# Moving the bias products of a graph layer's node stage behind the second lin product of a batch

### Which function is being tuned?

```python
def _layernorm(x, axis=-1, eps=1e-05):
    m = jnp.mean(x, axis=axis, keepdims=True)
    v = jnp.var(x, axis=axis, keepdims=True)
    return (x - m) / jnp.sqrt(v + eps)

def reference(x, src, dst, edge_attr_50, ...):
    h = jnp.maximum(_layernorm(x, axis=-1), 0.0)       # x: (100000, 128) f32
    W = jax.nn.relu(edge_attr_50 @ mlp_w1 + mlp_b1) @ mlp_w2 + mlp_b2
    messages = W * h[dst]                               # 25000 edges
    agg = jax.ops.segment_sum(messages, src, num_segments=h.shape[0])
    return x + ((h + agg) @ lin_w + lin_b)
```

### Which lines change?

In a batch, the closing bias products of quads 0 and 1 and the opening ones of quads 2 and 3 are issued together behind lin(b, 1). Before, each pair of quads had its own two behind lin(b, 0) and lin(b, 2). The lin product of quad 1 now opens its bank, and that of quad 2 now closes its own. The number of products is the same.

```diff
             def lin(b, q):
+                first_half = q < QUADS // 2
                 pe.wait_ge(relu_done[q], b + 1)
-                if q % 2 == 0 and (not isinstance(b, int) or b):
+                if first_half and (not isinstance(b, int) or b):
                     pe.wait_ge(added[q], b)
                 for k in range(QUAD):
                     last = nc.tensor.matmul(ps[:, QUADS + q, k * P:(k + 1) * P], hT[:, q, k * P:(k + 1) * P],
-                                            lw_sb[:, :], start=(q % 2 == 0 and k == 0), stop=(q % 2 == 1 and k == QUAD - 1),
+                                            lw_sb[:, :], start=(first_half and k == 0), stop=(not first_half and k == QUAD - 1),
                                             skip_group_check=True)
-                if q % 2 == 0:
-                    bias(b, q, False).then_inc(lin_done[q], 1)
-                    bias(b, q + 1, True)
-                else:
+                if q == QUADS // 2 - 1:
+                    for p in range(QUADS // 2):
+                        bias(b, p, False).then_inc(lin_done[p], 1)
+                    for p in range(QUADS // 2, QUADS):
+                        bias(b, p, True)
+                elif not first_half:
                     last.then_inc(lin_done[q], 1)
```

### Where does the old version spend its time?

One profiled execution on the slowest core, in us unless ns is written; L12 is line 12 of the kernel. 1 busy time (PEld: TensorE's weight loads), 2 busy tenths in 40 slices (PEclk: granted clock), 3 DMA queues, 4 the chain that ended last, 5 costly groups with the idle time before them and its releaser, 6 DMA issues.

```text
span 744.3 us, 14420 instructions
## 1 busy us (share of the span) xinstructions
PE 555.5 (75%) x3649; PEld 414.2 (56%) x3649; DVE 565.7 (76%) x2576; ACT 481.2 (65%) x1155; POOL 612.5 (82%) x651
## 2 busy tenths in 40 slices
PE   3999999999999999999999999999998200000000
PEld 2778887887888888888555565555566200000000
DVE  8999999999999999999899999999999200000000
ACT  5898899999999999998677777777776000000000
POOL 4888888888888888888388888888888888888883
PEclk9999999999999999999999999999999555555555
DMA  8799998999999998995466766666676444444432
GB/s 316 258 331 332 343 341 330 350 332 344 338 333 335 346 336 334 349 336 202 130 115 117 127 118 114 114 114 117 116 127 111 51 35 36 35 35 35 35 35 18
DMA packets 79306, 147.39 MB, mean 198 GB/s; under 512 B 9623, under 2 KB 60492, under 8 KB 66990
## 3 DMA queue, kind: packets, MB, share of 16 engines
q1 hardware_dynamic: 44574, 121.26, 46.3%
q0 software_dynamic: 34704, 25.85, 24.9%
HBM read 69.67 MB, written 77.40 MB: 198 GB/s over the span
## 4 chain that ended last, share of the span: by engine, by line
PE 47%; DVE 19%; POOL 18%; issue 10%; DMA 2%; ACT 1%; DVEq 1%; SPq 0%; POOLq 0%
PE ps L462 22%; POOL out_dram L398 18%; PE ps L447 14%; DVE eqs L941 8%; PE ps L453 7%; DVE stat L924 3%; PE ps L543 1%; DVE stat L835 1%; DVE xs L967 1%; PE ps L475 1%; PE ps L527 1%; DMA xs<-x_dram 1%; DMA out_dram<-xdst,sidx 1%; ACT hne L682 1%; DVE chain L798 1%
## 5 line engine op out<-in xcount | busy, mean ns | idle before, releaser
L398 POOL DMA_INDIRECT out_dram<-xdst,sidx x196 | 304.7, 1555 | 70.1 <-issue 54.9
L625 ACT ACTIVATE hn<-xs,chain 128x128 f32<-128x128 f32 x539 | 232.1, 487 | 2.3 <-DVE chain L822 2.3
L363 POOL DMA_INDIRECT xdst<-x_dram,dst_i x196 | 192.0, 979 | 33.1 <-issue 33.1
L462 PE MATMUL ps<-lw_sb,hT 128*128 128x128 f32 x1568 | 212.4, 279 | 0.0
L462 PEld LDWEIGHTS ps<-lw_sb,hT 128*128 128x128 f32 x1568 | 191.1, 192 | 4.2 <-issue 1.2
L835 DVE BATCH_NORM_STATS2 stat<-xs 128x6 f32<-128x128 f32 x776 | 176.9, 274 | 0.0
L830 DVE TENSOR_TENSOR xs<-ps,xs 128x512 f32<-128x512 f32 x196 | 134.1, 684 | 7.5 <-PE ps L453 2.1
L447 PE MATMUL ps<-ident,hn 128*128 128x128 f32 x784 | 126.7, 285 | 12.9 <-ACT hn L625 12.4
L357 POOL TENSOR_SCALAR hn<-xs,chain 128x128 f32<-128x128 f32 x245 | 110.4, 454 | 16.5 <-DVE chain L822 9.0
L447 PEld LDWEIGHTS ps<-ident,hn 128*128 128x128 f32 x784 | 85.3, 142 | 62.9 <-issue 51.8
L941 DVE SCALAR_TENSOR_TENSOR eqs<-ps,srcg,before 128x384 bf16<-128x384 f32 x196 | 117.0, 608 | 0.2 <-issue 0.2
(11 more groups left out here) (106 smaller groups left out, 514.9 us busy)
## 6 DMA issues: line engine op xcount, KB each, us to landing
xs<-x_dram SPq DMA_DIRECT2D x48, 1024.0 KB, 7.3
out_dram<-xs SPq DMA_DIRECT2D x48, 1024.0 KB, 5.2
y_dram<-xdst SPq DMA_DIRECT2D x49, 256.0 KB, 2.6
xs<-attr_t_dram SPq DMA_DIRECT2D x49, 100.0 KB
xdst<-x_dram,dst_i POOLq DMA_INDIRECT x196
out_dram<-xdst,sidx POOLq DMA_INDIRECT x196, 3.3
xs<-x_dram SPq DMA_DIRECT2D x2, 512.0 KB, 4.3
out_dram<-xs SPq DMA_DIRECT2D x4, 256.0 KB
```

Source lines behind the costliest of these rows:

```text
L363: nc.gpsimd.indirect_dma_start(xdst[:, t, :], None, x, bass.IndirectOffsetOnAxis(ap=dst_i[:, t:t + 1], axis=0)).then_inc(gathered_early if ...
L398: nc.gpsimd.indirect_dma_start(out, bass.IndirectOffsetOnAxis(ap=sidx[:, t:t + 1], axis=0), xdst[:, t, :], None, compute_op=ALU.add).then_ ...
L462: last = nc.tensor.matmul(ps[:, QUADS + q, k * P:(k + 1) * P], hT[:, q, k * P:(k + 1) * P], lw_sb[:, :], start=(q % 2 == 0 and k == 0), st ...
L625: last = nc.scalar.activation(hn[:, q, k, :], xs[:, s, t, :], ACT.Identity, bias=chain[:, s, 7, t:t + 1], scale=chain[:, s, 6, t:t + 1])
```

### What were the times without the change?

| | before |
|---|---|
| time, median of 3 runs | 745.98 us (745.18 to 747.73) |
| profiled execution: its time, its span | 746.06 us, 744.3 us |
| 20 to 340 us of the span (node stage), PE busy | 318.98 us |
| the same, DVE busy | 313.89 us |
| the same, ACT busy | 291.53 us |
| the same, POOL busy | 282.22 us |
| the same, granted TensorE clock | 1.00 |
| 460 to 600 us (edge stage), PE busy, granted clock | 113.65 us, 0.92 |
| 600 to 745 us (last scatters), PE busy, POOL busy | 1.27 us, 112.17 us |

### What did the forecast say?

The prediction took a ring through VectorE, ScalarE and TensorE without slack to bound each node-stage batch. An inserted turn (0.44 us) and lin (0.89) add 1.33 us, 62 us over some 47 batches: 746 + 62 = 808 us, range 792 to 820.

### What happened to the run time?

Slower: a run takes 8.7% more time than it did.

| | before | after |
|---|---|---|
| time, median | 746.0 us (745.18 to 747.73) | 810.34 us (809.77 to 811.85) |
| ratio to before, 95% interval | | 1.0866 (1.0852 to 1.088) |
| span of the profiled execution | 744.3 us | 810.1 us |
| granted TensorE clock, 20 to 340 us of the span | 1.00 | 1.00 |
| first and last start of ScalarE's root (48 batches) | 15.2, 342.9 us | 14.9, 408.5 us |

The change made the kernel 64 us slower. The whole of it lies in the node stage: its 47 intervals grew from 327.7 to 393.6 us, by 65.9 us, and the span grew by 65.8. (The medians are 64.3 us apart.)

The account below looks back on a forecast made before the run.

Parts of the forecast that it names:

- a ring through three engines: Node stage: VectorE's chain step, ScalarE's root and normalization, TensorE's turn, lin and bias, then VectorE's add bound each batch.
- the ring had no slack: Node stage: VectorE's add of quad 0 starts 0.1 us behind the end of the first bias, which releases it.
- the insertion costs 1.33 us per batch in full: Between lin(b, 0) and its bias: a turn of 0.44 us and a lin of 0.89 us add their lengths.
- The edge stage kept its length: Edge stage: claimed to keep its length, so the whole added time falls in the node stage.
- The sum of 62 us for 47 batches: Node stage: 1.33 us more per batch over some 47 batches, 62 us added to 746.
- TensorE's saving becomes idle time: TensorE, node stage: some 0.15 to 0.25 us saved per batch falls behind the ring's bias and becomes idle time.
- The granted clock stayed at 1.00: TensorE, node stage: busy for some 80% of the stage, with no fall of the clock expected.
- The way to 740 us: Add at 206.19 not held by bias; shorter TensorE batch gives 0.13 us for each of 48; faster by over 0.3%: 0.05.

### Why was the prediction right, and where its sum was off?

The cause of the 64 us is a ring through three engines that had no slack. VectorE's chain step that ends the variances of the next batch releases ScalarE's root; the last normalization of quad 2 stands behind it; TensorE's turn and lin follow; the closing bias product releases VectorE's add of quad 0; and behind that add, in order, stands the next chain step. The change put a turn (0.44 us) and a lin (0.89 us) between the lin of quad 0 and that product. From the start of the chain step to the start of the add it was 2.85 us and became 4.17. VectorE's adds waited 68.2 us in all for bias products. With this one product put back ahead of the turn, the other three still grouped, the kernel took 760.42 us. With it alone moved, in the kernel before, it took 822.68 us. And with the four products grouped as in the change but ScalarE's root moved behind the relu of quad 0, so that the ring no longer holds that first turn and lin, it took 759.48 us.

Point by point:

- That the ring had no slack was right. The prediction put 0.1 us between the first bias's end and the add, as it took half of a pair's 0.53 us for the first product. One product alone takes 0.32 us, so in the batch that it read that product ended at 206.15 us, and the add started 0.04 us behind it. The wait that appeared was 1.42 us, for 1.33 us inserted.
- That the insertion costs 1.33 us per batch in full was right: the stretch from chain step to add grew by 1.32 us. The edge stage kept its length: from the last root to the end of the span it was 401.4 us and is 401.6.
- The sum of 62 us for 47 batches was a little small. The batch grew by 1.40 us on average (6.97 to 8.37), the node stage by 65.9. The missing term is VectorE's own half of the ring, from the add of quad 0 to the next chain step, which the prediction took as fixed. In the batches read it was 4.12 us (206.19 to 210.31) and became 4.26 (201.92 to 206.18). The first two of the three small steps on the statistics now fall beside GpSimd's normalizations: from the first of the three to the third it is 0.61 us, where it was 0.28. Against that, the add of quad 1 comes 1.57 us behind the add before it, where it was 1.69, with its lin ending 0.04 us ahead of it, and the remaining steps lose 0.07 us. That the two partly cancelled was luck; the prediction weighed neither. With GpSimd's two normalizations of quad 3 replaced by a memset this half took 3.86 us and the kernel 793.27 us, 17 us less.
- That TensorE's saving becomes idle time was right: its busy time fell from 555.5 to 544.6 us, and the kernel was slower. The granted clock stayed at 1.00 in the node stage with TensorE busy for 257.24 of 320 us, 80%, as forecast.
- The way to 740 us, an add that isn't held by the bias, is refuted by the profile after: VectorE stood idle for 1.42 us ahead of that add, until the bias.
- What the prediction didn't see is a second ring, with some 0.2 us of slack in a batch of 6.97. It leads from the same root along TensorE's first three quads to the add of quad 2, which stands right ahead of the next chain step. Opening quads 2 and 3 early puts one more pair of bias products ahead of quad 2's lin, and makes TensorE's part of this ring 0.38 us longer (5.30 to 5.68 us). With quads 0 and 1 as before and only this done, the kernel took 762.01 us. In the change it is hidden behind the longer ring, so the forecast didn't suffer; a forecast of 750 us made later for the kernel with one product put back did, by 10 us.

The Trainium skill, Perfetto Trace Analysis, section "Identifying the Most-Contended Engine", says to optimize the engine of highest occupancy first, and to judge TensorE's headroom by MFU (the share of the peak arithmetic rate) or by the busy share of its weight loads and not by its matmuls. In the node stage before, TensorE's weight loads were busy for 258.52 of 320 us (81%) and VectorE for 313.89 (98%), so by that rule VectorE comes first; no run here made VectorE's work shorter in the kernel before. By its matmuls (318.98 us) TensorE looked fullest, and taking 10.9 us of work from it made the kernel 64 us slower. Neither share tells which release the ring waits for.

### What carries over to other kernels?

When two engines look full and hand work back and forth, look for the ring: start at one instruction, follow its releases through all engines until it comes back in the next batch, and sum both halves. An engine's total work says nothing of what an order costs; what counts is how much stands ahead of each release in an in-order queue. So a release that closes such a ring should be the first thing behind its last input. Grouping is free only where it puts nothing ahead of such a release, even when nobody waits for the moved instructions themselves: the opening products cost some 14 us by standing ahead of another quad's lin. After one ring is mended look for the next one: here the second had only some 0.2 us of slack per batch.

### What did the runs show of the hardware?

A bfloat16 product of 512 columns among float32 ones takes 0.32 us alone and 0.53 us as a pair, so some 0.11 us is paid once per group (three take 0.75 us, again some 0.21 for each further one), and the turn behind a group takes 0.59 us where it takes 0.44 behind a lin. The change halves the number of groups; by these pieces that saves 0.26 us per batch (0.11 and 0.15), against a ring 1.4 us longer.

VectorE's small ops with both inputs in SBUF (128x16 f32) took 437 and 312 ns on average in the change, where they ran beside GpSimd's tensor_scalar, and 187 and 180 ns with a memset in its place. Which op it hits changed from run to run. With the root moved the same two took 189 and 180 ns with nothing taken away, and the chain step behind them took 370 ns in the median where it took 160 in the change. With one product put back it took 301 ns, with only quads 2 and 3 opened early 274 ns, each time with a tensor_scalar of GpSimd recorded beside it; for the chain step no run took GpSimd's op away.

The Trainium skill, SBUF — State Buffer, section "Who interferes with whom", says that a VectorE instruction with two SBUF inputs contends with a GpSimd instruction that reads SBUF, and not with one that only writes it. The memset run agrees: GpSimd still wrote the same tiles, and the delay was gone, though the memset is also shorter. The same page of the Trainium skill, section "Summary: rules for kernel authors", says that of two such instructions the second one to issue is blocked until the first is done. Here the op that gained most gained 0.25 us on average beside a GpSimd op of some 0.48 us, and by the recorded starts VectorE's was the earlier one by 0.13 us; that doesn't decide it.
